# PNA column loop: gathers written out, with their indices read from the source table

### What does this kernel compute?

```python
def _pna_layer(h, src, dst, Mw, Mb, Uw, Ub, bn_g, bn_b, mix_w, mix_b):
    msg = jnp.concatenate([h[src], h[dst]], axis=-1) @ Mw.T + Mb
    deg = jax.ops.segment_sum(jnp.ones((msg.shape[0],), msg.dtype), dst, num_segments=N)
    s1 = jax.ops.segment_sum(msg, dst, num_segments=N)
    s2 = jax.ops.segment_sum(msg * msg, dst, num_segments=N)
    mx = jax.ops.segment_max(msg, dst, num_segments=N)
    mn = jax.ops.segment_min(msg, dst, num_segments=N)
    ...
    var = jax.nn.relu(s2 / degc - mean * mean)
    std = jnp.sqrt(var + STD_EPS)
    agg = jnp.concatenate([mx, mn, std, var], axis=-1)
    ...
for l in range(NUM_LAYERS):
    h = _pna_layer(h, src_sl, dst_sl, Mw[l], ...)
    ...
```

### What was edited?

GpSimd's loop of gathers is written out for all 98 groups. Each gather takes its indices from `src_pt` itself. GpSimd waits for VectorE's count of running maxima and minima (`s_run`) where it waited for the copy, and VectorE makes no copies any more. Cut to its core:

```diff
-        idx_now = sb("idx_now", [P, RING, Q], I32)
...
             for l in range(LAYERS):
                 pool.wait_ge(s_a_out, 16 * NG * l + 16 * NG)
-                def gather(first, k):
-                    slot, n = k % RING, len(cols_of(k)) if isinstance(first, int) and first == 0 else Q
-                    pool.wait_ge(s_const, N_CONST)
-                    pool.wait_ge(s_idx, GT * l + first + (k + 1))
-                    pool.sem_inc(s_past, 1)
-                    for j in range(n):
+                if l:
+                    pool.wait_ge(s_run, 2 * T * l)
+                else:
+                    pool.wait_ge(s_lists, 16 * N_LISTS)
+                for k in range(GT):
+                    if k >= RING:
+                        pool.wait_ge(s_run, 2 * T * l + 2 * Q * (k - RING + 1))
+                    for j, t in enumerate(cols_of(k)):
                         nc.gpsimd.indirect_dma_start(
-                            rows_g[:, slot, j, :], None, a_dram,
-                            bass.IndirectOffsetOnAxis(ap=idx_now[:, slot, j:j + 1], axis=0)).then_inc(s_gat[slot], 16)
-
-                for k in range(RING):
-                    gather(0, k)
-                with pool.Fori(0, TURNS) as turn:
-                    for k in range(2 * RING):
-                        gather(2 * RING * turn + RING, k)
-                for k in range(FIRST, GT):
-                    gather(0, k)
+                            rows_g[:, k % RING, j, :], None, a_dram,
+                            bass.IndirectOffsetOnAxis(ap=src_pt[:, t:t + 1], axis=0)).then_inc(s_gat[k % RING], 16)
...
-            def first_indices(l):
-
-                if l:
-                    dve.wait_ge(s_run, 2 * T * l)
-                for k in range(RING):
-                    V.tensor_copy(idx_now[:, k, :], src_pt[:, Q * k:Q * k + Q]).then_inc(s_idx, 1)
...
-                def take_indices(first, k):
-                    n = len(cols_of(k)) if isinstance(first, int) and first == 0 else Q
-                    V.tensor_copy(idx_now[:, k % RING, 0:n], src_pt[:, ds(Q * first + Q * k, n)]).then_inc(s_idx, 1)
...
-                    if not whole or k + RING < GT:
-                        dve.wait_ge(s_run, 2 * Q * i + (2 * T * l + 2 * n))
-                        if whole:
-                            take_indices(0, k + RING)
-                        else:
-                            take_indices(2 * RING * turn + RING, k + RING)
...
-                if l + 1 < LAYERS:
-                    first_indices(l + 1)
```

More of the change, by code:

```diff
@@ L397, in gnn_kernel @@
         s_run = sem("s_run")
-        s_idx = sem("s_idx")
         s_last_turned = sem("s_last_turned")
@@ L1149, in told_by @@
                 return made[0]
-            first_indices(0)
             for i in range(NG):
```

### What does the profiler show before the change?

How to read it: one execution, slowest core, us unless ns; L and a number is a source line. 1 busy time by engine, 2 the same in 40 slices (tenths; PEclk the granted TensorE clock), 3 DMA queues, 4 the chain that set the end, 5 groups by cost and what they waited for, 6 DMA issues and landing times. The chain is left out here.

```text
span 3654.7 us, 49138 instructions
## 1 busy us (share of the span) xinstructions
PE 2354.4 (64%) x11868; PEld 1332.6 (36%) x11915; DVE 2190.4 (60%) x6896; ACT 665.8 (18%) x1474; POOL 1289.6 (35%) x1342
## 2 busy tenths in 40 slices
PE   5999889987979965445456654444547644544463
PEld 2444345744646632222224322222224322222232
DVE  6998776473354555555556655555557555555566
ACT  0245622520131120000001400000003200000012
POOL 3000000002000056566652456565650555555630
PEclk8999989998989987677678777676778776766786
DMA  3123366264435445445441344444430544444421
GB/s 117 54 108 137 133 235 228 90 220 159 160 122 175 160 162 170 153 155 169 143 150 49 102 165 157 139 163 135 168 125 5 174 157 135 166 138 147 154 77 36
DMA packets 151740, 510.85 MB, mean 140 GB/s; under 512 B 32178, under 2 KB 51280, under 8 KB 150720
## 3 DMA queue, kind: packets, MB, share of 16 engines
q1 hardware_dynamic: 94254, 348.65, 27.2%
q0 software_dynamic: 43536, 93.43, 9.2%
q10 hardware_dynamic: 13826, 67.12, 4.6%
HBM read 278.95 MB, written 230.13 MB: 139 GB/s over the span
## 5 line engine op out<-in xcount | busy, mean ns | idle before, releaser
L685 POOL DMA_INDIRECT rows_g<-a_dram,idx_now x1173 | 1137.2, 970 | 1251.1 <-DMA a_dram<-g 482.4
L1834 PE MATMUL psum<-hs,slab 128*128 128x384 bf16 x6600 | 1207.2, 343 | 140.8 <-issue 91.2
L1834 PEld LDWEIGHTS psum<-hs,slab 128*128 128x128 bf16 x6600 | 676.9, 103 | 687.6 <-issue 310.4
L1235 DVE SCALAR_TENSOR_TENSOR run<-run,mask_pt,rows_g 128x128 f32<-128x128 f32 x1170 | 404.2, 345 | 296.1 <-issue 254.2
L1238 DVE SCALAR_TENSOR_TENSOR run<-run,mask_pt,rows_g 128x128 f32<-128x128 f32 x1170 | 402.5, 344 | 43.6 <-issue 30.3
L2025 PE MATMUL psum<-identity,std_now 128*128 128x128 f32 x75 | 31.1, 415 | 529.9 <-ACT std_now L1658 471.4
L1771 PE MATMUL psum<-onehot_key,onehot_lane 128*128 128x512 bf16 (+1 forms) x1921 | 351.5, 337 | 26.2 <-issue 21.0
L2032 PE MATMUL psum<-w_U,vturned 128*128 128x384 f32 x150 | 116.1, 875 | 321.2 <-ACT vturned L1666 320.8
L801 DVE TENSOR_SCALAR onehot_key<-key_row,key_at 128x1600 bf16<-128x1600 f16 x492 | 309.7, 629 | 0.0
L1658 ACT ACTIVATE std_now<-var_now,eps 128x128 f32<-128x128 f32 x75 | 30.1, 401 | 1398.7 <-DVE var_now L1197 815.5
L1771 PEld LDWEIGHTS psum<-onehot_key,onehot_lane 128*128 128x128 bf16 x1968 | 158.3, 99 | 204.5 <-issue 31.4
(11 more groups left out here) (342 smaller groups left out, 2825.1 us busy)
## 6 DMA issues: line engine op xcount, KB each, us to landing
slab<-at_part SPq DMA_DIRECT2D x200, 800.0 KB
scan_dram<-run SPq DMA_DIRECT2D x291, 512.0 KB
at_part<-part_now ACTq DMA_DIRECT2D x50, 800.0 KB, 4.0
sums_dram<-run ACTq DMA_DIRECT2D x43, 576.0 KB, 3.3
rows_g<-a_dram,idx_now POOLq DMA_INDIRECT x1173
rows_g<-in_attr SPq DMA_DIRECT2D x43, 148.5 KB
a_dram<-g SPq DMA_DIRECT2D x15, 320.0 KB, 2.8
agg<-sel_dram SPq DMA_DIRECT2D x3, 1600.0 KB
```

Of the source, the lines that this page charges most:

```text
L685: nc.gpsimd.indirect_dma_start(rows_g[:, slot, j, :], None, a_dram, bass.IndirectOffsetOnAxis(ap=idx_now[:, slot, j:j + 1], axis=0)).then_ ...
L1235: V.scalar_tensor_tensor(at[:, 0:D], before[:, 0:D], mark, rows, ALU.add, ALU.max).then_inc(s_run, 1)
L1834: T_.matmul(ps[:, 0:3 * D], counts[:, k * P:(k + 1) * P], hs[:, k, at:at + 3, :].rearrange("p s f -> p (s f)"), start=(k == 0), stop=False ...
```

### What were the times without the change?

| what | value |
|---|---|
| time, median of 3 | 3129.13 us (3126.72 to 3130.56) |
| span of the profiled execution | 3654.7 us |
| PE busy | 2354.4 us (64%) |
| DVE busy | 2190.4 us (60%), 6896 instructions |
| POOL busy | 1289.6 us (35%), 1342 instructions |
| ACT busy | 665.8 us (18%) |
| DMA, over the span | 510.85 MB, mean 140 GB/s |

### What did the forecast say?

The prediction took VectorE to bound the column loop: 282 copies at 0.3 us save 85 us, layer starts 2 us more, and 65 of the 87 us were counted, giving 3064 us, 8 times in 10 between 2980 and 3130 us.

### What happened to the run time?

The edit hardly moved the run time (+0.21%).

| kernel | time, median | runs | range |
|---|---|---|---|
| before | 3125.82 us | 20 | 3121.79 to 3130.56 |
| changed | 3133.07 us | 20 | 3127.53 to 3137.02 |

The changed kernel takes 1.0021 of the time of the kernel before, 95% interval 1.0014 to 1.0027: 7 us slower, where 65 us faster was forecast.

A forecast was written before the change was run, and what follows sets the result against it.

The forecast's parts named there:

- VectorE sets the pace: Column loop: VectorE bounds a block at about 25 us, GpSimd needs some 20 us, so time off VectorE shortens the block.
- the whole sum: Copies removed from the column loop and layer starts: 282 x 0.3 = 85 us, plus 2 us, of which 65 us counted.
- TensorE waits for what comes of VectorE's variances: Column loop: TensorE too waits for VectorE, supporting VectorE as the bound; no size given.
- 65 of the 87 us: Whole kernel: 87 us saved on copies, 65 us kept because GpSimd may take over as bound in the unrecorded execution.
- A copy with its wait costs 0.55 us: Between groups: copy, wait and changeover cost 0.55 us; 0.3 us a group saved, an estimate, 85 us for 282.
- 1173 written-out gathers: GpSimd's stream: 0.35 us more a gather, block 25.6 us, time near 3170 us; slower by over 0.2%: 0.14.

### Why was the prediction wrong?

**The main cause.** In every kernel of this case that makes all of its gathers GpSimd sets the pace of the column loop. It starts one gather after another at 1.28 us, 391 times a layer, three layers: 1497 us of the 3124 in a second record of the kernel before, and 1503 us in the changed one, without a pause beyond the 0.3 us ahead of every gather. The copies that the change removed were made by VectorE, which hands four gathers' indices over with each. So the change took work off an engine that had time to spare: VectorE's wait for landed rows (ahead of the running maxima and minima that it takes of them, the running steps) went from 335.1 us to 466.7 us, 131.6 us more, and that is where the saving went. Two runs show it from both sides. With the 294 copies put back into the changed kernel the time was 3124.0 us, no longer than that of the kernel before (0.9998 of it, 0.9989 to 1.0007). With half of the gathers left out the changed kernel took 2662.9 us, and there the same 294 copies cost 140.6 us (2803.5 us).

**"VectorE sets the pace; a block (sixteen gathers with their running steps) takes about 25 us; so time taken off VectorE shortens it."** This is the step that failed. It was read from a record that spanned 3654.7 us while the kernel took 3126 unrecorded, and the excess was not spread evenly: the three gather loops held 408.8 us of it (1906.0 us against 1497.2 in the second record, which spanned 3123.6 us). GpSimd's 407.9 us of waiting for copies, the row that the whole sum leaned on, is 31.1 us in the second record, in waits of 0.3. The block is 20.4 us, and sixteen gathers fill all of it. Even in the long record it was not VectorE's work that made the block long, since VectorE was busy for 2190.4 us in it and for 2167.0 us in the second; it paused, and for what is not shown. The record of 3654.7 us held a hint: 1173 gathers at 0.97 us and 0.30 us of gap are 1490 us that GpSimd needs in any case, and the loops' 1906 us less the whole excess of 525 us would be 1381 us, less than that. How the excess was spread could not be seen in it.

That TensorE waits for what comes of VectorE's variances was read rightly, but it says nothing of the pace: these waits add up to 493.1 us in the second record and to 499.7 us in the changed kernel, with GpSimd setting the pace in both.

**"In the unrecorded execution GpSimd takes over and part of the saving is lost: I count 65 of the 87 us."** The direction was right and the size was wrong; the 65 were not worked out from anything. GpSimd held the pace from the start, and none of the 87 us was left.

**"A copy with its wait costs 0.55 us, 0.3 us of which are saved."** Where VectorE is the bound (half of the gathers left out), 294 copies cost 140.6 us, 0.48 us each. The size read from the timeline was nearer than the discounted one; in the changed kernel two groups follow each other at 0.26 us, so nothing of the 0.55 us stayed. It doesn't matter for the outcome, since the time was spare.

**"1173 written-out gathers may have their instructions brought in anew, at 0.35 us each, and the time ends near 3170 us."** No run shows such a cost. The kernel before with its gathers written out and nothing else took 1.0000 of its time (0.9991 to 1.0009), and its gathers start 1.280 us apart, against 1.278 in the loop. The sum was also off: it set the longer gathers against the block of 25 us. In a loop that GpSimd paces at 20.4 us a block, 0.35 us more for each of 1173 gathers would be 411 us and not 41. That the kernel did come out slower is no credit to this way; the cause is another one.

**The 7 us on the slow side.** They come from VectorE's side. With the copies and the waits ahead of them put back, and GpSimd's program left as changed, they were gone (3124.0 us), and with the waits alone put back the kernel took 3120.8 us, 0.9979 of the kernel before (0.9970 to 0.9988). In these waits VectorE stands still at the end of a group of eight running steps until its own last step is done. So the change removed a wait that was useful to the engine that sets the pace.

The records place the time in the gathers: they are busy for 1146.8 us in the changed kernel, 1140.6 us in the kernel before, 1138.3 us with the waits alone put back. These are single records, and the times of one kernel spread over some 9 us, so the sizes are less sure than the times. With half of the gathers left out the effect is larger: a gather took 1009 ns on average without copies and waits and 968 ns with both.

A gather takes longer, on average, while VectorE runs. Sorted by what VectorE did in its first 0.94 us, the changed kernel's gathers took 0.943 us on average with VectorE idle (299 of them) and 0.990 us beside running steps alone (523). In the kernel before it was 0.944 us (202) and 0.979 us (427), and with the waits put back 0.944 us (244) and 0.978 us (571). So the changed kernel has more gathers beside an idle VectorE, not fewer; what rose is the mean of those beside the steps. That the wait shortens the kernel is shown; by what path VectorE's steps lengthen a gather, and why a short pause between groups relieves it, is not, and was not tried.

The Trainium skill, "SBUF — State Buffer", section "SBUF: two separate sides", says that VectorE and GpSimd share one pair of ports to SBUF under an exclusive lock, and that a VectorE instruction in a two-port mode keeps GpSimd from writing the descriptors of its DMAs. In this case a gather is longer beside VectorE's running steps, but on average by 0.03 to 0.05 us of 0.94, far less than being kept out for a whole step of 0.35 us would make it. Whether these steps take the shared ports at all, no run here shows.

The Trainium skill, "Perfetto Trace Analysis", section "What "DMA-bound" means", counts among the bounds of a DMA-bound kernel the sequencer of the engine that issues the DMAs, when its track is solid with them. By that reading both kernels are bound on GpSimd's issue in the loop, and the records agree: there is no gap over 0.4 us between the gathers of a layer, and in the changed kernel the 16 DMA engines are 59% busy from 1300 to 1500 us:

```profile
1300.00:1500.00 200.00, 122.00 (x560) 65.88 (x560) 123.83 (x439) 7.73 (x20) 152.15 (x158) 0.76 0.59 193
```

(That is the view by stretches of the changed kernel: the stretch and its length, then busy us and instructions of PE, PEld, DVE, ACT and POOL, granted clock, DMA share, GB/s.) GpSimd reads as 152.15 of 200 us busy because the 0.30 us ahead of each of the 158 gathers don't count: 158 times 0.30 is the other 47 us.

### What carries over to other kernels?

Compare the span of a record with the unrecorded time before reading anything from it. Where it is 17% longer, waits of that size may belong to the record alone, and what survives is a count times a duration (a gather took 970 ns in the long record and 972 ns in the second): instructions times busy time plus the fixed gap gives a floor for each engine, and the engine whose floor fills the stage in the unrecorded time is likely the bound, however much it seems to wait; a second record, or a kernel with fewer of its instructions, tells. Here that was GpSimd with its 1173 indirect DMAs. Work taken off another engine became a wait of that engine, so fewer or cheaper gathers are what shortens such a loop: halving them took 467 us.

### What did the runs show of the hardware?

- An indirect DMA that gathers 128 rows of 512 bytes holds GpSimd for 0.94 us at least, and the next one follows 0.30 us later, 1.28 us from start to start on average (391 in a row in 498 to 503 us), whether it is in a hardware loop or written out and whether its indices lie in the small copied tile or in the whole table.
- Beside VectorE's running maxima and minima the same gather takes 0.98 to 0.99 us on average, against 0.94 with VectorE idle. A wait of about 0.25 us after every eight steps made the kernel 12 us faster than the changed kernel (3120.8 against 3133.1 us, from runs beside the same kernel before at 3126.8 and 3125.8 us).
- A VectorE copy of 128x4 integers, 0.17 us busy, with the wait on its own engine ahead of it costs 0.48 us where VectorE sets the pace (140.6 us for 294, with half of the gathers left out), and nothing where GpSimd does.
- One record of a kernel can be 17% longer than its unrecorded executions with the same busy times: 3654.7 us against 3126, VectorE busy 2190.4 us against 2167.0 in a record of 3123.6 us, and the excess in pauses.
